# Handing the gated output of a long convolution on in two halves of eight channels

## Chip, cores and metric

One core of one Trainium2 chip. The metric is the device time of one execution in microseconds (us), lower is better. Engines are named as the profile names them: PE is TensorE (PEld its weight loads), DVE is VectorE, ACT is ScalarE, POOL is GpSimd, SP is SyncE, which here issues most transfers. Lines are those of the kernel before.

## What is computed

A layer with two branches over 4096 tokens of 256 channels, `x + attn(xn) + ffn(xn)` with `xn` the layer norm of `x`. The part that matters here is the first branch, two causal convolutions of 128 taps per channel, each followed by a gate:

```python
proj = (layernorm(xn) @ W_in + b_in)          # v, x1 and x2, 256 channels each
y = v
for kern, xi in ((k0, x1), (k1, x2)):
    y = fft_conv(y, kern, T) * xi             # along the tokens, channel by channel
out = xn + y @ W_out + b_out
```

The second branch is `(silu(xn @ wg.T) * (xn @ wu.T)) @ wd.T` with 768 hidden channels.

## The kernel before

A convolution of one channel is four small matmuls against a band matrix made of its taps: two for the block of 128 tokens itself, two for the block before. Every source is kept as two float16 parts, a high one (rounded) and a low one (the difference), so that products keep nearly float32 precision; `e` or index 0 is the high part, 1 the low one.

The work runs over NG = 16 groups `G` of CG = 16 channels. In each group TensorE does, in this order (`body`, line 534): the first convolution, v = 0 (`conv_channel`, line 494, one channel at a time), then a projection of later channels (`project_beside`, line 482), then the second convolution, v = 1. A step of the FFN is dealt out between the channels of each of the three (`ffn_part`, line 424), so three FFN steps go with each group. In the last two groups nothing is left to project, and in the first convolutions of groups 14 and 15 and the second of group 15 two channels at a time run ahead of each FFN part (`convolve_ahead`, line 473).

Each group's 16 channels lie in two PSUM banks of CH = 8 channels, half `h` = 0 and 1. After the first convolution each half goes: ScalarE copies the low part out of PSUM (`copy_lo`, line 696), VectorE adds it to the high part into `y1f` (`add_halves`, line 995), GpSimd multiplies by x1 (`gate_1`, line 1288, one instruction for each half). Then come the two steps that the change touches, each one instruction for all 16 channels, 512 elements in each partition: ScalarE rounds the scaled `y1f` to float16 (`round_y1`, line 704, instruction at line 708), and VectorE computes the low part (`split_y1`, line 1003, instruction at line 1005, a scalar_tensor_tensor with `y1f` and the rounded half as inputs, both in SBUF). TensorE's second convolution waits for both ahead of its first channel:

```python
if v == 1 and i == 0:
    pe.wait_ge(y1h_ready, G + 1)
    pe.wait_ge(y1l_ready, G + 1)
```

After the second convolution `copy_lo` and `add_halves` come again for each half, and GpSimd gates with x2 (`gate_2`, line 1295).

Each engine has its own queue, written out by hand in program order; semaphores join them. Around the change the queues are:

- ScalarE (line 717): `silu`, `copy_lo` of both halves, `round_h` of an FFN step, `round_y1`, then `silu` and `round_h` of the next FFN step, `round_v` (line 652), and so on. In groups 14 and 15 `round_y1` comes ahead of `round_h`.
- VectorE (line 1050): `add_halves`, `hidden` (line 977, the FFN's product), `add_halves`, in odd groups from 3 on `fold` (line 987, two instructions), `split_h` (line 983), `split_y1`, then `scale_bank` (line 832, takes a projected PSUM bank out), `hidden`, `scale_bank`, `split_h`, `add_halves` of the second convolution, `hidden`, `split_h`, `add_halves`. In groups 14 and 15 `split_y1` comes ahead of `split_h`.
- GpSimd (line 1301): two or three `residual` (line 1232, two instructions each), `gate_1` for both halves, `add_x1_bias` for the next group (line 1223, instruction at line 1230), then `add_bias` (line 1187, instruction at line 1195) and `split_v` (line 1197, instruction at line 1201) twice each for the channels just projected, then `gate_2` for both halves.

The first convolution of an even group waits for `split_v` of the two groups before (`vl_ready`), and each half of a convolution waits until `add_halves` has emptied its PSUM bank (`c_added`). SyncE loads the band matrices of the next group as soon as TensorE is done with the same half of this one (`conv_mm`, line 287).

Of the kernel before, what the change touches and what calls it, by code (L numbers as in the profile page):

```python
# [8 lines left out]
ACT = mybir.ActivationFunctionType  # L9
# [8 lines left out]
def hyena_ffn_kernel(nc, x, W_in, b_in, k0, k1, gamma, beta, W_out, b_out, w_gate, w_up, w_down, out):  # L18
# [15 lines left out]
    CH = CG // 2  # L34
# [38 lines left out]
    Y1_SCALE = 0.5 / (TOP * K * KTOP)  # L73
# [6 lines left out]
    with ExitStack() as ctx:  # L80
# [3 lines left out]
        def sem(name):  # L84
            return ctx.enter_context(nc.semaphore(name))
# [40 lines left out]
        y1f = ybuf[:, 0:2 * D].rearrange("p (c b) -> p c b", b=NB)  # L126
        y1hl = ybuf[:, 2 * D:4 * D].bitcast(F16).rearrange("p (e c b) -> p e c b", e=2, b=NB)
# [6 lines left out]
        def borrow(name, flat, n):  # L134
# [64 lines left out]
        conv_mm = [sem(f"conv_mm{i}") for i in range(2)]  # L199
        lo_copied, c_added, y1_ready, y1h_ready, y1l_ready, y2_ready = (  # L200
            sem("lo_copied"), sem("c_added"), sem("y1_ready"), sem("y1h_ready"), sem("y1l_ready"), sem("y2_ready"))
# [42 lines left out]
        def banks_of(G):  # L244

            return None if G >= NG - 2 else NPB * (G // 2 + 1) + 2 * (G % 2)
# [51 lines left out]
        def _(pe):  # L298
            def mm(o, w, m, start, stop):
                return nc.tensor.matmul(o, w, m, start=start, stop=stop, skip_group_check=True)  # L300
# [26 lines left out]
            def x1_evicted(j):  # L327

                if X1[j] == "A":
                    pe.wait_ge(x1a_ready, nth(X1, j, "A"))  # L330
                else:
                    pe.wait_ge(x1v_ready, nth(X1, j, "V"))
# [161 lines left out]
            def conv_channel(G, v, i):  # L494

                r, g = divmod(G, 2)
                if i % CH == 0:
                    pe.wait_ge(band_loaded[v][i // CH], 16 * (G + 1))
                if v == 0 and i == 0:
                    if g == 0:  # L500
                        pe.wait_ge(vh_ready, NPB * (r + 1))
                        pe.wait_ge(vl_ready, NPB * (r + 1))
                    if G == 0:
                        x1_evicted(NB // 2 - 2)
                        x1_evicted(NB // 2 - 1)
                if v == 1 and i == 0:
                    pe.wait_ge(y1h_ready, G + 1)
                    pe.wait_ge(y1l_ready, G + 1)
                half_unit = 4 * G + 2 * v + i // CH
                if i % CH == 0 and half_unit >= 2:  # L510
                    pe.wait_ge(c_added, half_unit - 1)
                src = vhl[:, r % 2, :, g * CG + i, :] if v == 0 else y1hl[:, :, i, :]

                o = bank_c[i // CH][:, (i % CH) * 2 * NB:(i % CH + 1) * 2 * NB].rearrange("p (e b) -> p e b", e=2)
                T0 = [bands[:, v, i, f, (1 - v) * P:(2 - v) * P] for f in range(2)]
                T1 = [bands[:, v, i, f, v * P:(v + 1) * P] for f in range(2)]
                mm(o, T0[0], src, True, False)
                mm(o[:, :, 1:NB], T1[0], src[:, :, 0:NB - 1], False, False)
                mm(o[:, 0, 1:NB], T1[1], src[:, 0, 0:NB - 1], False, False)
                last = mm(o[:, 0, :], T0[1], src[:, 0, :], False, True)  # L520
                if i % CH == CH - 1:
                    last.then_inc(conv_mm[v], 1)
# [84 lines left out]
        def _(act):  # L607
# [44 lines left out]
            def round_v(n):  # L652
                r, m = divmod(n, NPB)
                act.wait_ge(vx_ready, n + 1)
                nc.scalar.copy(vhl[:, r % 2, 0, :, PB * m:PB * (m + 1)], vx[:, r % 2, 0, :, PB * m:PB * (m + 1)]).then_inc(vh_ready, 1)  # L655
# [40 lines left out]
            def copy_lo(G, v, h):  # L696

                act.wait_ge(conv_mm[v], 2 * G + h + 1)
                if 4 * G + 2 * v >= 2:
                    act.wait_ge(c_added, 4 * G + 2 * v + h - 1)  # L700
                o = bank_c[h][:, :].rearrange("p (c e b) -> p e c b", e=2, b=NB)
                nc.scalar.copy(conv_lo[:, h, :, :], o[:, 1, :, :]).then_inc(lo_copied, 1)  # L702

            def round_y1(G):
                act.wait_ge(y1_ready, 2 * (G + 1))
                if G > 0:
                    act.wait_ge(conv_mm[1], 2 * G)
                nc.scalar.activation(y1hl[:, 0, :, :], y1f[:, :, :], ACT.Copy, scale=Y1_SCALE).then_inc(y1h_ready, 1)  # L708

            act.wait_ge(ffn_consts, 1)  # L710
            act.wait_ge(kpad_stored, 16 * 5)
            def ffn(n, ops):
                for op in ops:
                    if n >= 0:
                        op(n)

            for G in range(NG):
                n = SG * G - LATE
                if G < NG - 2:
                    ffn(n, [silu])  # L720
                    copy_lo(G, 0, 0)
                else:
                    copy_lo(G, 0, 0)
                    ffn(n, [silu])
                copy_lo(G, 0, 1)
                if G < NG - 2:
                    ffn(n, [round_h])
                    round_y1(G)
                else:
                    round_y1(G)  # L730
                    ffn(n, [round_h])
                ffn(n + 1, [silu, round_h])
                if banks_of(G) is not None:
                    round_v(banks_of(G))
                if G < NG - 1:
                    silu(n + 2)
                    copy_lo(G, 1, 0)
                else:
                    copy_lo(G, 1, 0)
                    silu(n + 2)  # L740
                if banks_of(G) is not None:
                    round_v(banks_of(G) + 1)
                if G < NG - 1:
                    round_h(n + 2)
                    copy_lo(G, 1, 1)
                else:
                    copy_lo(G, 1, 1)
                    round_h(n + 2)
# [27 lines left out]
        def _(dve):  # L776
            chain = [0]

            def link(ins):

                chain[0] += 1
                ins.then_inc(dve_chain, 1)
                dve.wait_ge(dve_chain, chain[0])
# [216 lines left out]
                o = bank_c[h][:, :].rearrange("p (c e b) -> p e c b", e=2, b=NB)  # L1000
                nc.vector.tensor_tensor(y1f[:, h * CH:(h + 1) * CH, :], o[:, 0, :, :], conv_lo[:, h, :, :], ALU.add).then_inc(c_added, 1)  # L1001

            def split_y1(G):
                dve.wait_ge(y1h_ready, G + 1)
                nc.vector.scalar_tensor_tensor(out=y1hl[:, 1, :, :], in0=y1f[:, :, :], scalar=Y1_SCALE, in1=y1hl[:, 0, :, :],  # L1005
                                               op0=ALU.mult, op1=ALU.subtract).then_inc(y1l_ready, 1)

            def token_max(G):
# [41 lines left out]
            for G in range(NG):  # L1050
                n = SG * G - LATE

                if G == NG - 2:
                    diagonal_of_maxima()
                if G == NG - 1:
                    link(token_max(G - 1))
                elif G > 0:
                    token_max(G - 1)
                add_halves(G, 0, 0)
                if G < NG - 2:  # L1060
                    if n >= 0:
                        hidden(n)
                    add_halves(G, 0, 1)
                else:
                    add_halves(G, 0, 1)
                    hidden(n)

                if G >= 3 and G % 2 == 1:
                    fold((G - 3) // 2)
                if G < NG - 2:  # L1070
                    if n >= 0:
                        split_h(n)
                    split_y1(G)
                else:
                    split_y1(G)
                    split_h(n)

                if banks_of(G) is not None:
                    scale_bank(banks_of(G))
                if n + 1 >= 0:  # L1080
                    hidden(n + 1)
                if banks_of(G) is not None:
                    scale_bank(banks_of(G) + 1)
                if n + 1 >= 0:
                    split_h(n + 1)
                if G == NG - 8:
                    output_scales()
                if G == NG - 6:
                    output_weights()
                if G == NG - 4:  # L1090
                    output_maxima()
                if G == NG - 2:
                    scale_output_weights()
                if G == NG - 1:
                    split_output_weights()
                    nc.vector.tensor_reduce(earlier, ymax[:, 0:NG - 1, :].rearrange("p g b -> p b g"), AX.X, ALU.max)

                add_halves(G, 1, 0)
                if G < NG - 1:
                    hidden(n + 2)  # L1100
                    split_h(n + 2)
                    add_halves(G, 1, 1)
                else:
                    add_halves(G, 1, 1)
                    hidden(n + 2)
# [232 lines left out]
```

## Time and profile before

| | |
|---|---|
| median of 3 runs | 339.22 us (339.11 to 339.55) |
| the profiled execution | 339.5 us, span from first to last instruction 336.4 us |
| PE busy | 304.7 us, 91% of the span |
| DVE busy | 248.3 us, 74% |
| POOL busy | 213.2 us, 63% |
| ACT busy | 178.1 us, 53% |
| TensorE's mean granted clock | 0.981 |

Times in the rows below are microseconds from the span's start, durations in us unless marked ns. A row of the timeline is one instruction, or several of one kind that follow each other (x2); the bracket at its end tells how long the engine sat idle before it and which instruction released it. A duration runs from the instruction's issue to its last write, so two instructions on one engine overlap a little.

### The profile page before, as it was taken

Reading aid. Unit: us, or ns where it says so; the run is one execution under the profiler, and the core shown is the slowest. Engines: PE = TensorE matmul, PEld = TensorE weight load, DVE = VectorE, ACT = ScalarE, POOL = GpSimd, SP = SyncE. Lnnn points to the kernel's source line nnn. Section 1 sums busy time; section 2 is a strip of 40 time slices with the busy share of each in tenths; the row PEclk is TensorE's granted clock in tenths of the full one; section 3 lists DMA queues with packets and bytes.
Section 4 is the critical chain, followed back from the end, with each engine's and each line's share of the span. In section 5 each row is a group of like instructions: output and inputs, shape, how many; then the busy total and the mean of one; then the engine's idle time right before and its main releaser. Section 6 shows DMA issues by size and latency. Waiting matters only on the chain.

```text
span 336.4 us, 11840 instructions
## 1 busy us (share of the span) xinstructions
PE 304.7 (91%) x4945; PEld 238.0 (71%) x4945; DVE 248.3 (74%) x512; ACT 178.1 (53%) x373; POOL 213.2 (63%) x292
## 2 busy tenths in 40 slices
PE   0859898988899999999999999999999999989993
PEld 0348677976667777787777877777777867558982
DVE  2689999864485775695576679678666777979994
ACT  3737996744343544434444444453544534479991
POOL 6799879267878888677785868867777662200000
PEclk9967999999999999999999999999999999999998
DMA  7992043167869678796787868778687888101345
GB/s 225 343 365 67 7 146 165 38 249 272 351 220 380 229 289 311 262 376 218 329 304 275 366 229 336 276 282 348 241 362 256 299 351 312 46 0 65 126 149 168
DMA packets 21505, 81.01 MB, mean 241 GB/s; under 512 B 1478, under 2 KB 12618, under 8 KB 13258
## 3 DMA queue, kind: packets, MB, share of 16 engines
q1 hardware_dynamic: 19458, 77.47, 62.2%
q0 software_dynamic: 1840, 2.36, 2.4%
q8 instruction: 41, 0.67, 0.8%
q10 hardware_dynamic: 152, 0.40, 0.5%
q14 instruction: 14, 0.11, 0.1%
HBM read 75.50 MB, written 4.72 MB: 238 GB/s over the span
## 4 chain that ended last, share of the span: by engine, by line
PE 48%; DVE 20%; ACT 11%; POOL 10%; issue 7%; DMA 2%; POOLq 0%; DVEq 0%; SPq 0%; ACTq 0%
PE bank_c L300 13%; PE bank_p L300 9%; PE bank_u L300 8%; PE bank_g L300 8%; PE bank_d L300 8%; ACT vx L764 3%; DVE hhl L985 3%; ACT vx L756 3%; DVE sgh L980 3%; POOL ybuf L1292 2%; POOL res L1235 2%; DMA bands<-in_L_attn_W_in 2%; ACT hhl L694 2%; POOL res L1236 2%; DVE stats L796 2%
## 5 line engine op out<-in xcount | busy, mean ns | idle before, releaser
L300 PE MATMUL bank_d<-wd,hhl 128*128 128x256 f16 x384 | 84.3, 271 | 0.3 <-DVE hhl L985 0.2
L300 PEld LDWEIGHTS bank_p<-wq,xT 128*128 128x128 f16 x1536 | 70.6, 99 | 17.0 <-issue 2.8
L300 PE MATMUL bank_p<-wq,xT 128*128 128x64 f16 x1536 | 80.0, 194 | 2.6 <-DVE wq L877 2.6
L300 PEld LDWEIGHTS bank_c<-ybuf,bands 128*128 128x128 f16 x1024 | 51.4, 96 | 21.6 <-issue 5.0
L300 PE MATMUL bank_u<-xT,wgu 128*128 128x512 f16 x192 | 66.2, 378 | 0.4 <-DVE sgh L980 0.4
L300 PE MATMUL bank_g<-xT,wgu 128*128 128x512 f16 x192 | 66.2, 377 | 0.0
L300 PE MATMUL bank_c<-ybuf,bands 128*128 128x64 f16 (+3 forms) x1024 | 60.2, 184 | 4.3 <-DVE ybuf L1005 4.3
L300 PEld LDWEIGHTS bank_c<-vhl,bands 128*128 128x128 f16 x1024 | 49.0, 96 | 18.8 <-issue 3.5
L300 PE MATMUL bank_c<-vhl,bands 128*128 128x64 f16 (+3 forms) x1024 | 57.3, 184 | 2.4 <-DVE x1y L824 1.2
L694 ACT CAST hhl<-sgh 128x512 f16<-128x512 f32 x48 | 29.7, 619 | 47.3 <-DVE sgh L980 47.3
L1195 POOL TENSOR_TENSOR vx<-vx,bias 128x512 f32<-128x512 f32 x32 | 37.8, 1183 | 25.8 <-DVE vx L837 25.8
L985 DVE TENSOR_TENSOR hhl<-sgh,hhl 128x512 f16<-128x512 f32 x48 | 39.9, 832 | 13.5 <-ACT hhl L694 12.5
L1298 POOL TENSOR_TENSOR x1y<-ybuf,vx 128x256 f32<-128x256 f32 x32 | 23.3, 728 | 30.3 <-DVE ybuf L1001 30.3
L702 ACT COPY xr<-bank_c 128x256 f32<-128x256 f32 x64 | 23.7, 371 | 35.0 <-PE bank_c L300 34.9
L1001 DVE TENSOR_TENSOR ybuf<-bank_c,xr 128x256 f32<-128x256 f32 x64 | 26.7, 419 | 20.4 <-ACT xr L702 20.2
L688 ACT ACTIVATE sgh<-bank_g,cst 128x512 f32<-128x512 f32 x48 | 32.7, 682 | 15.2 <-PE bank_g L300 15.1
L300 PEld LDWEIGHTS bank_d<-wd,hhl 128*128 128x128 f16 x384 | 36.9, 97 | 2.8 <-issue 1.1
L980 DVE SCALAR_TENSOR_TENSOR sgh<-bank_u,cst,sgh 128x512 f32<-128x512 f32 x48 | 35.5, 739 | 0.0
L1201 POOL TENSOR_TENSOR vhl<-vx,vhl 128x256 f16<-128x256 f32 x32 | 23.2, 731 | 10.7 <-ACT vhl L655 10.7
L1005 DVE SCALAR_TENSOR_TENSOR ybuf<-ybuf 128x512 f16<-128x512 f32 x16 | 14.0, 875 | 18.6 <-ACT ybuf L708 18.4
L300 PE MATMUL bank_c<-wq,xr 128*128 128x256 f16 x192 | 26.7, 277 | 0.3 <-DVE xr L830 0.2
L1292 POOL TENSOR_TENSOR ybuf<-ybuf,x1y 128x256 f32<-128x256 f32 x32 | 25.4, 814 | 1.6 <-DVE ybuf L1001 1.6
(191 smaller groups left out, 553.2 us busy)
## 6 DMA issues: line engine op xcount, KB each, us to landing
bands<-taps_seq SPq DMA_DIRECT2D x64, 1024.0 KB, 8.1
out<-res SPq DMA_DIRECT2D x8, 512.0 KB, 3.0
res<-in_L_attn_x SPq DMA_DIRECT2D x3, 1024.0 KB, 16.2
res<-in_L_attn_x SPq DMA_DIRECT2D x2, 512.0 KB, 6.1
bands<-in_L_attn_W_in SPq DMA_DIRECT2D x1, 768.0 KB, 6.5
bands<-in_L_ffn_w_gate POOLq DMA_DIRECT2D x1, 768.0 KB, 11.0
bands<-in_L_ffn_w_up POOLq DMA_DIRECT2D x1, 768.0 KB, 14.0
vx<-in_L_ffn_w_down POOLq DMA_DIRECT2D x1, 768.0 KB, 16.0
```

Of the source, the lines that this page charges most:

```text
L300: return nc.tensor.matmul(o, w, m, start=start, stop=stop, skip_group_check=True)
L688: nc.scalar.activation(sgh[:, n % 2, :], bank_g[:, :], ACT.Silu, scale=c(C_GS)).then_inc(sg_ready, 1)
L694: nc.scalar.copy(hhl[:, n % 3, 0, :], sgh[:, n % 2, :]).then_inc(hh_ready, 1)
L702: nc.scalar.copy(conv_lo[:, h, :, :], o[:, 1, :, :]).then_inc(lo_copied, 1)
L980: nc.vector.scalar_tensor_tensor(out=sgh[:, n % 2, :], in0=bank_u[:, :], scalar=c(C_HS), in1=sgh[:, n % 2, :], op0=ALU.mult, op1=ALU.mult) ...
L985: nc.vector.tensor_tensor(hhl[:, n % 3, 1, :], sgh[:, n % 2, :], hhl[:, n % 3, 0, :], ALU.subtract).then_inc(hl_ready, 1)
L1001: nc.vector.tensor_tensor(y1f[:, h * CH:(h + 1) * CH, :], o[:, 0, :, :], conv_lo[:, h, :, :], ALU.add).then_inc(c_added, 1)
L1005: nc.vector.scalar_tensor_tensor(out=y1hl[:, 1, :, :], in0=y1f[:, :, :], scalar=Y1_SCALE, in1=y1hl[:, 0, :, :], op0=ALU.mult, op1=ALU.subt ...
L1195: nc.gpsimd.tensor_tensor(tile, tile, off, ALU.add).then_inc(vx_ready, 1)
L1201: nc.gpsimd.tensor_tensor(vhl[:, r % 2, 1, :, blocks], vx[:, r % 2, 0, :, blocks], vhl[:, r % 2, 0, :, blocks], ALU.subtract).then_inc(vl_ ...
L1292: nc.gpsimd.tensor_tensor(y1f[:, chans, :], y1f[:, chans, :], x1y2[:, G * CG + h * CH:G * CG + (h + 1) * CH, :], ALU.mult).then_inc(y1_rea ...
L1298: nc.gpsimd.tensor_tensor(x1y2[:, G * CG + h * CH:G * CG + (h + 1) * CH, :], y1f[:, h * CH:(h + 1) * CH, :], vx[:, r % 2, 1, g * CG + h * ...
```

## The change

`round_y1` and `split_y1` take a half `h` and do eight channels, 256 elements in each partition, in each call; both are called twice in a row at the place where they were called once. The waits follow: `round_y1(G, h)` waits for `gate_1(G, h)` alone and for TensorE being done with the same half of the group before, `split_y1(G, h)` for its rounded half, and TensorE waits for a half ahead of channels 0 and 8 instead of for both ahead of channel 0. The order of everything else stays.

```diff
@@ conv_channel @@
-                if v == 1 and i == 0:
-                    pe.wait_ge(y1h_ready, G + 1)
-                    pe.wait_ge(y1l_ready, G + 1)
+                if v == 1 and i % CH == 0:
+                    pe.wait_ge(y1h_ready, 2 * G + i // CH + 1)
+                    pe.wait_ge(y1l_ready, 2 * G + i // CH + 1)
@@ ScalarE @@
-            def round_y1(G):
-                act.wait_ge(y1_ready, 2 * (G + 1))
+            def round_y1(G, h):
+                chans = slice(h * CH, (h + 1) * CH)
+                act.wait_ge(y1_ready, 2 * G + h + 1)
                 if G > 0:
-                    act.wait_ge(conv_mm[1], 2 * G)
-                nc.scalar.activation(y1hl[:, 0, :, :], y1f[:, :, :], ACT.Copy, scale=Y1_SCALE).then_inc(y1h_ready, 1)
+                    act.wait_ge(conv_mm[1], 2 * (G - 1) + h + 1)
+                nc.scalar.activation(y1hl[:, 0, chans, :], y1f[:, chans, :], ACT.Copy, scale=Y1_SCALE).then_inc(y1h_ready, 1)
...
-                    round_y1(G)
+                    round_y1(G, 0)
+                    round_y1(G, 1)
@@ VectorE @@
-            def split_y1(G):
-                dve.wait_ge(y1h_ready, G + 1)
-                nc.vector.scalar_tensor_tensor(out=y1hl[:, 1, :, :], in0=y1f[:, :, :], scalar=Y1_SCALE, in1=y1hl[:, 0, :, :],
+            def split_y1(G, h):
+                chans = slice(h * CH, (h + 1) * CH)
+                dve.wait_ge(y1h_ready, 2 * G + h + 1)
+                nc.vector.scalar_tensor_tensor(out=y1hl[:, 1, chans, :], in0=y1f[:, chans, :], scalar=Y1_SCALE, in1=y1hl[:, 0, chans, :],
                                                op0=ALU.mult, op1=ALU.subtract).then_inc(y1l_ready, 1)
...
-                    split_y1(G)
+                    split_y1(G, 0)
+                    split_y1(G, 1)
```

## Rows read from the trace of the kernel before

**Rows 1.** The page, chain that ended last, shares of the span by engine.

```profile
PE 48%; DVE 20%; ACT 11%; POOL 10%; issue 7%; DMA 2%; POOLq 0%; DVEq 0%; SPq 0%; ACTq 0%
```

**Rows 2.** Timeline, PE: starts of convolutions in groups 0 to 4 and 14.

```profile
78.68 0.26 PE L300 MATMUL bank_c<-ybuf,bands 128*128 128x64 f16 x4 [1.39 <-DVE ybuf L1005]
...
93.01 0.26 PE L300 MATMUL bank_c<-ybuf,bands 128*128 128x64 f16 x4 [1.76 <-DVE ybuf L1005]
...
97.73 0.26 PE L300 MATMUL bank_c<-vhl,bands 128*128 128x64 f16 x4 [0.22 <-POOL vhl L1201]
...
122.11 0.26 PE L300 MATMUL bank_c<-ybuf,bands 128*128 128x64 f16 x4 [0.34 <-DVE ybuf L1005]
...
126.83 0.26 PE L300 MATMUL bank_c<-vhl,bands 128*128 128x64 f16 x4 [0.22 <-POOL vhl L1201]
...
136.56 0.26 PE L300 MATMUL bank_c<-ybuf,bands 128*128 128x64 f16 x4
...
276.39 0.26 PE L300 MATMUL bank_c<-ybuf,bands 128*128 128x64 f16 x4 [0.78 <-DVE ybuf L1005]
```

**Rows 3.** Chain of waits that ended last, group 1: start, us, what.

```profile
92.67 0.68 DVE vx L837
...
94.70 1.32 DVE hhl L985
...
99.11 0.73 POOL x1y L1298
```

**Rows 4.** Timeline, POOL, ACT and DVE, group 1.

```profile
89.78 1.42 POOL L1292 TENSOR_TENSOR ybuf<-ybuf,x1y 128x256 f32<-128x256 f32 x2
91.16 1.05 POOL L1230 TENSOR_TENSOR x1y<-x1y,bias 128x512 f32<-128x512 f32 x1
...
91.23 0.63 ACT L708 ACTIVATE ybuf<-ybuf 128x512 f16<-128x512 f32 x1 [3.25 <-POOL ybuf L1292]
...
91.90 0.85 DVE L1005 SCALAR_TENSOR_TENSOR ybuf<-ybuf 128x512 f16<-128x512 f32 x1 [3.15 <-ACT ybuf L708]
```

**Rows 5.** Timeline, POOL and DVE, group 1, some 3 us later.

```profile
94.69 1.07 POOL L1195 TENSOR_TENSOR vx<-vx,bias 128x512 f32<-128x512 f32 x1 [0.17 <-DVE vx L837]
95.71 1.76 POOL L1201 TENSOR_TENSOR vhl<-vx,vhl 128x256 f16<-128x256 f32 x2
...
94.70 1.60 DVE L985 TENSOR_TENSOR hhl<-sgh,hhl 128x512 f16<-128x512 f32 x1
```

**Rows 6.** Timeline, DVE and POOL, group 9.

```profile
204.51 1.02 DVE L985 TENSOR_TENSOR hhl<-sgh,hhl 128x512 f16<-128x512 f32 x1
205.68 1.31 DVE L1005 SCALAR_TENSOR_TENSOR ybuf<-ybuf 128x512 f16<-128x512 f32 x1
...
204.93 1.51 POOL L1230 TENSOR_TENSOR x1y<-x1y,bias 128x512 f32<-128x512 f32 x1
```

**Rows 7.** Groups of instructions by form: shapes, count, busy us, mean ns, idle before.

```profile
L980 DVE SCALAR_TENSOR_TENSOR sgh<-bank_u,cst,sgh 128x512 f32<-128x512 f32 x48 | 35.5, 739 | 0.0
...
L655 ACT CAST vhl<-vx 128x256 f16<-128x256 f32 x32 | 12.9, 404 | 2.7 <-POOL vx L1195 2.7
...
L1130 DVE SCALAR_TENSOR_TENSOR res<-bank_d,lns,res 128x256 f32<-128x256 f32 x16 | 7.5, 474 | 0.0
```

**Rows 8.** Timeline, PE and DVE: first convolution of group 15, then its split_y1.

```profile
280.29 0.42 DVE L1001 TENSOR_TENSOR ybuf<-bank_c,xr 128x256 f32<-128x256 f32 x1
...
280.86 0.37 PE L300 MATMUL bank_c<-vhl,bands 128*128 128x64 f16 x8
...
287.66 0.68 DVE L1005 SCALAR_TENSOR_TENSOR ybuf<-ybuf 128x512 f16<-128x512 f32 x1
288.26 0.68 DVE L985 TENSOR_TENSOR hhl<-sgh,hhl 128x512 f16<-128x512 f32 x1
```

**Rows 9.** Timeline, POOL and PE, start of group 10.

```profile
209.95 1.76 POOL L1201 TENSOR_TENSOR vhl<-vx,vhl 128x256 f16<-128x256 f32 x2
...
211.97 0.26 PE L300 MATMUL bank_c<-vhl,bands 128*128 128x64 f16 x4
```

More of the change, by code:

```diff
@@ L727, in _ @@
                     ffn(n, [round_h])
-                    round_y1(G)
-                else:
-                    round_y1(G)
+                    round_y1(G, 0)
+                    round_y1(G, 1)
+                else:
+                    round_y1(G, 0)
+                    round_y1(G, 1)
                     ffn(n, [round_h])
@@ L1072, in _ @@
                         split_h(n)
-                    split_y1(G)
-                else:
-                    split_y1(G)
+                    split_y1(G, 0)
+                    split_y1(G, 1)
+                else:
+                    split_y1(G, 0)
+                    split_y1(G, 1)
                     split_h(n)
```

## The prediction

> **What bounds the kernel now.** I read the page first. The chain that ended last lies on TensorE for 48% of the span, on VectorE for 20%, and on ScalarE and GpSimd for about a tenth each [rows 1]: TensorE is the main bound, but other engines hold the end for long stretches. The next question is what TensorE waits for at the place of the change, the start of the second convolution. The timeline of TensorE answers it: it waits for line 1005 (`split_y1`) in four of sixteen groups, in group 0 for 1.39 us, in group 1 for 1.76, in group 3 for 0.34 and in group 14 for 0.78, 4.27 us together [rows 2]. From group 4 to 13 it does not wait there; group 4's second convolution starts with no idle time shown, though it passes four semaphore waits [rows 2]. So at most some 4.3 us are to be had, a little over 1%, and only in groups 0, 1, 3 and 14.
>
> Whether that time stays gained depends on who holds TensorE up next. In groups 2 and 4 the first convolution waits too, for GpSimd's `split_v` (line 1201) [rows 2]. The chain of waits shows where that comes from: in group 1 it leaves TensorE after `split_y1` and runs `scale_bank` (92.67), hidden, `split_h` (94.70), then GpSimd's `gate_2` (99.11), the residuals and the next `gate_1` [rows 3]. In groups 0 to 3 the real loop is VectorE, ScalarE and GpSimd handing on to each other, with `gate_1`, `round_y1` and `split_y1` as links, and TensorE is pulled along. **So what counts is not when the first half of y1 is ready, but when VectorE is done with the second half** and can start `scale_bank`.
>
> **Who holds split_y1.** In group 1 `gate_1` runs twice from 89.78 to 91.20, `add_x1_bias` (line 1230) from 91.16 to 92.21, `round_y1` from 91.23 to 91.86, and `split_y1` is issued at 91.90 but ends at 92.75 [rows 4]. It takes 0.85 us there and 0.68 in group 15, where no `add_x1_bias` runs [rows 8]. 92.75 is 0.54 us after the GpSimd instruction's end, twice the 0.265 us by which 256 elements lengthen such an instruction [rows 7]. I read this as exclusion: a VectorE instruction with two SBUF inputs stands still while GpSimd's is running, then streams. It works the other way round too: in group 9 `split_h`, issued first at 204.51, ends at 205.53, and `add_x1_bias`, from 204.93, takes 1.51 instead of 1.05 us and ends at 206.44, 0.91 later; `split_y1`, waiting since 205.68, ends 0.55 after that [rows 6]. And a waiting VectorE instruction goes ahead of GpSimd's next one: `split_h` at 94.70 waits out `add_bias` (94.69 to 95.76) and ends 0.54 later at 96.30, while line 1201, already started at 95.71, stands behind it, two of them taking 1.76 us [rows 5].
>
> **The change, part by part.** *Price of a half.* A ScalarE conversion of 256 elements takes 0.40 us (line 655) against 0.63 for `round_y1` whole [rows 4, 7]. For VectorE, scalar_tensor_tensor of 512 elements takes 739 ns and of 256 takes 474, so 256 elements are 0.265 us [rows 7]: a half of `split_y1` takes about 0.68 - 0.27 = 0.41 us free, and 0.55 - 0.27 = 0.28 behind a GpSimd instruction. Back to back, `split_y1` gives way to the next instruction after 0.60 us [rows 8]; two halves need 2 x (0.60 - 0.265) = 0.67, so 0.07 more.
>
> *Group 1, the pattern of groups 0 to 3 and 14.* The first `gate_1` ends at 89.78 + 0.71 = 90.49. ScalarE's first half then runs 90.52 to 90.92 and VectorE's is issued at 90.96, during the second `gate_1`, which ends at 91.20. It is the waiting one, so it goes next and ends at 91.20 + 0.28 = 91.48. TensorE starts 0.26 after VectorE's end (92.75 to 93.01 now), so at 91.74 instead of 93.01: **1.27 us earlier**. But `add_x1_bias` is pushed behind this half and ends at 91.48 + 0.91 = 92.39. VectorE's second half, issued near 91.7, waits for that and ends at 92.67 instead of 92.75: **the loop gains only some 0.08 us**, say 0.07. TensorE does not feel the late second half: it is ready 0.93 us after the first, and eight channels of four matmuls at 0.26 us take 2.1 us without their FFN matmuls [rows 2].
>
> *What happens to TensorE's 1.27 us.* It arrives early at group 2's and group 4's first convolution and waits there for `split_v`, which comes as late as VectorE's chain makes it. Four links of 0.07 give TensorE 0.28 us at group 4. From there TensorE runs without waiting for y1 and keeps that.
>
> *Groups 4 to 13.* The extra 0.07 us of VectorE and some 0.17 of ScalarE per group lie beside TensorE's work. If that cover is gone, each group costs 0.07. One place is bare: in group 9 line 1201 ends at 211.71 and TensorE starts at 211.97, the same 0.26 us hand-over [rows 9]. I charge 0.07 there.
>
> *Groups 14 and 15.* Group 14 has the pattern of group 1, but next TensorE waits for VectorE's `add_halves` (280.29, TensorE at 280.86 [rows 8]) in the same chain, so 0.07 of the 0.78 stays. In group 15 there is no `add_x1_bias`, and `split_y1` stands behind `fold` in a VectorE queue that is full: +0.07.
>
> *Nothing charged.* The 32 waits added on TensorE, because four met waits at 136.56 show no idle time [rows 2]; if each stalled, it would show at channel 8. No transfer is added or moved past another; the taps' transfers follow TensorE's halves.
>
> **Sum:** -0.28 + 0.07 - 0.07 + 0.07 = -0.21 us. The profiled execution took 339.5 (span 336.4 and 3.1 around it), so 339.3; it lay 0.3 over the median of 339.22. Against the median: **339.0 us**. The half behind GpSimd is bounded below by its 0.265 of streaming and above by the free 0.41, so a link gains between 0.1 and loses 0.2, and the sum lies between -0.4 and +1.1.
>
> A rule of the Trainium skill weighs against the change: VectorE: DVE Perf Modes, The TRN2 errata, says that SBUF latency is exposed between instructions, so that each extra instruction pays a fixed cost, and advises tiles of at least 512 elements. The Vector Engine (DVE) Microarchitecture Reference, Measured stream behaviour on trn2, puts that cost at about 75 ns; as an estimate from this page, sixteen extra instructions would be 1.2 us if nothing hid them. The rows' 0.07 agrees in size.
>
> **The rivals.**
> *The halves do not exclude GpSimd as the whole did*, or the second slips in before `add_x1_bias`. Then the chain shortens by 0.63 + 0.85 - 0.40 - 0.41 = 0.67 per group, the free prices; with 0.6 in groups 0 and 1, after which TensorE's own pace binds and keeps its other waits (0.34 and 0.22 [rows 2]) and some 0.4 at group 14, this gives about 2.2 us: 337.0. Against it: every `split_y1` beside `add_x1_bias` ends 0.55 after it. Chance 0.13. All 4.27 us (335.0) needs `split_v` early as well: 0.02.
> *The order at the port turns elsewhere.* In group 1 GpSimd is issued 0.01 us ahead of `split_h`, which so takes 1.60 instead of about 0.7 [rows 5]. A small shift turning this in one or two groups saves 0.9 each: 338.1. Against it: both hang on the same `hidden`, so they move together. Chance 0.13.
> *The extra instruction is exposed everywhere (slower).* If ScalarE's half takes over 0.6 us, VectorE's first half misses the gap after `gate_1`, both wait out `add_x1_bias`, and every group's chain is 0.07 longer. In groups 0 to 3, 9, 14 and 15 that is 0.5 us; with the middle groups uncovered it is 16 x 0.07 = 1.1: 340.3. For it: group 9's bare edge. Against it: 0.40 against the 0.6 allowed [rows 4, 7]. Chance 0.13.
>
> **How the numbers follow.** A difference of 0.2% is 0.7 us, about what a measurement of this kernel can tell from none. My forecast, most of the gain handed back, has 0.59, with a range of its own from 338.6 to 339.7. Faster by more than that: 0.13 + 0.13 + 0.02 = 0.28; slower: 0.13. The range to hold it 8 times in 10 reaches into both sides: 337.2 to 340.1.
>
> **What would show it.** Right: TensorE's waits for line 1005 nearly gone, but longer waits for `split_v`, `add_halves` or line 1201 at the first convolutions of groups 1, 2, 4 and 15; `add_x1_bias` at 1.2 to 1.3 us; the second half ending about 1.5 us after the second `gate_1`. Wrong: `scale_bank` in groups 0 to 3 starting half a microsecond sooner after `gate_1`, or `add_x1_bias` unchanged with both halves behind it.

## The result and the profile after

The changed kernel takes 337.41 us in the median of five runs (337.10 to 338.69), against 339.11 (338.51 to 339.55) for five of the kernel before: a ratio of 0.9957 with an interval of 0.9936 to 0.9977. It is 1.7 us faster, where 339.0 had been forecast, most of the gain being handed back.

The page's chain that ended last, after (shares of the span by engine, as [rows 1]):

```profile
PE 55%; DVE 18%; ACT 10%; POOL 7%; issue 6%; DMA 2%; POOLq 0%; DVEq 0%; SPq 0%; ACTq 0%
```

TensorE has a larger share of the chain, GpSimd and VectorE smaller ones. Where TensorE idled ahead of its convolutions is summed up by the groups of instructions: shapes, count, busy us, mean ns, then the idle time just before them and its releasers. First the kernel before, then after; `ybuf` is the source of the second convolution, `vhl` that of the first.

```profile
L300 PE MATMUL bank_c<-vhl,bands 128*128 128x64 f16 (+3 forms) x1024 | 57.3, 184 | 2.4 <-DVE x1y L824 1.2 <-DVE ybuf L1001 0.8 <-POOL vhl L1201 0.4
L300 PE MATMUL bank_c<-ybuf,bands 128*128 128x64 f16 (+3 forms) x1024 | 60.2, 184 | 4.3 <-DVE ybuf L1005 4.3
```

```profile
L300 PE MATMUL bank_c<-vhl,bands 128*128 128x64 f16 (+3 forms) x1024 | 57.3, 184 | 4.3 <-DVE ybuf L1004 1.9 <-DVE x1y L827 1.2 <-POOL vhl L1207 1.1
L300 PE MATMUL bank_c<-ybuf,bands 128*128 128x64 f16 (+3 forms) x1024 | 60.3, 184 | 0.6 <-ACT ybuf L709 0.5
...
L1009 DVE SCALAR_TENSOR_TENSOR ybuf<-ybuf 128x256 f16<-128x256 f32 x32 | 23.2, 739 | 9.5 <-ACT ybuf L709 9.5
```

Ahead of the second convolutions 4.3 us of idle time became 0.6. Ahead of the first ones 2.4 became 4.3: `add_halves` (line 1004 now) holds TensorE for 1.9 us instead of 0.8, `split_v` (line 1207 now) for 1.1 instead of 0.4. So half of the 3.7 us came back at the next convolution already. A busy column can mislead: VectorE's halves count 23.2 us, where the 16 whole ones (mean 875 ns) counted 14.0, as an instruction that stands behind GpSimd's counts as busy: in group 1 the second half counts 0.99 us (below), behind `add_x1_bias`.

The timeline of TensorE, after, where it waited in groups 1, 2, 4, 14 and 15:

```profile
83.00 0.26 PE L300 MATMUL bank_c<-vhl,bands 128*128 128x64 f16 x4 [0.96 <-DVE ybuf L1004]
...
92.51 0.26 PE L300 MATMUL bank_c<-ybuf,bands 128*128 128x64 f16 x4 [0.48 <-ACT ybuf L709]
...
93.05 0.39 PE L300 MATMUL bank_g<-xT,wgu 128*128 128x512 f16 x1 [0.28 <-ACT sgh L688]
...
98.41 0.26 PE L300 MATMUL bank_c<-vhl,bands 128*128 128x64 f16 x4 [0.55 <-POOL vhl L1207]
...
127.36 0.26 PE L300 MATMUL bank_c<-vhl,bands 128*128 128x64 f16 x4 [0.55 <-POOL vhl L1207]
...
276.70 0.39 PE L300 MATMUL bank_g<-xT,wgu 128*128 128x512 f16 x1 [0.46 <-ACT sgh L688]
...
283.67 0.37 PE L300 MATMUL bank_c<-vhl,bands 128*128 128x64 f16 x8 [0.48 <-DVE ybuf L1004]
```

Beside [rows 2]: 1.39 and 1.76 us in groups 0 and 1 became nothing and 0.48, and 0.22 twice became 0.55 twice, with a new wait for `silu` (0.28) half a microsecond after the start in group 1. The timeline of GpSimd, ScalarE and VectorE in group 1, after, answers to [rows 4]:

```profile
90.56 1.42 POOL L1298 TENSOR_TENSOR ybuf<-ybuf,x1y 128x256 f32<-128x256 f32 x2
91.93 1.23 POOL L1236 TENSOR_TENSOR x1y<-x1y,bias 128x512 f32<-128x512 f32 x1
...
91.31 0.42 ACT L709 ACTIVATE ybuf<-ybuf 128x256 f16<-128x256 f32 x1 [2.55 <-POOL ybuf L1298]
...
92.00 0.42 ACT L709 ACTIVATE ybuf<-ybuf 128x256 f16<-128x256 f32 x1 [0.27 <-POOL ybuf L1298]
...
91.76 0.49 DVE L1009 SCALAR_TENSOR_TENSOR ybuf<-ybuf 128x256 f16<-128x256 f32 x1 [2.25 <-ACT ybuf L709]
92.45 0.99 DVE L1009 SCALAR_TENSOR_TENSOR ybuf<-ybuf 128x256 f16<-128x256 f32 x1 [0.20 <-ACT ybuf L709]
```

The second `gate_1` ends at 91.98, VectorE's first half at 92.25, `add_x1_bias` at 93.16, the second half at 93.44. TensorE starts at 92.51, 0.26 after the first half; the bracket names ScalarE only because its second half (to 92.42) was the last to arrive by the profile. I call the time from the end of the second `gate_1` to the end of VectorE's split **the link**: it was 1.55 us [rows 4] and is 1.46. The next link hangs on it: from the start of `gate_1` to the end of `split_v` it was 7.69 us in groups 1 and 2 (89.78 to 97.47 in group 1 [rows 4, 5]) and is 7.60 and 7.59.

So inside the span only some 0.4 us should have gone. The rest needed another place, and the run list has it: the time of an execution less its span. The first gate started at 76.48 in the profiled execution of after, 1.0 later than before; nothing up to there is in the change, and that execution was the longest of five.

| | before, 5 runs | after, 5 runs |
|---|---|---|
| time of the profiled execution, its span | 339.5, 336.4 | 338.69, 336.8 |
| the stretch, first `gate_1` to the second half of group 15's first convolution | 207.76 | 207.19 |
| time less span, profiled execution | 3.1 | 1.89 |

### The profile page after: what moved, and what is told of

It reads as the page before. It is cut to its first block, busy times and chain, and to the rows that moved or that the text cites. A ratio compares the mean times of both kernels' runs of the same rounds, so it can differ in the third digit from the quotient of the medians.

```text
span 336.8 us, 11903 instructions
## 1 busy us (share of the span) xinstructions
PE 308.6 (92%) x4945; PEld 240.1 (71%) x4945; DVE 258.0 (77%) x528; ACT 181.3 (54%) x389; POOL 214.0 (64%) x292
## 4 chain that ended last, share of the span: by engine, by line
PE 55%; DVE 18%; ACT 10%; POOL 7%; issue 6%; DMA 2%; POOLq 0%; DVEq 0%; SPq 0%; ACTq 0%
PE bank_c L300 13%; PE bank_p L300 13%; PE bank_u L300 9%; PE bank_d L300 9%; PE bank_g L300 9%; ACT vx L767 3%; ACT vx L759 3%; DVE sgh L983 2%; DMA bands<-in_L_attn_W_in 2%; DVE hhl L988 2%; DVE xT L819 2%; DVE stats L799 2%; DVE vx L840 1%; POOL ybuf L1298 1%; POOL res L1241 1%
## 5 line engine op out<-in xcount | busy, mean ns | idle before, releaser
L988 DVE TENSOR_TENSOR hhl<-sgh,hhl 128x512 f16<-128x512 f32 x48 | 40.7, 849 | 13.6 <-ACT hhl L694 12.7
L1304 POOL TENSOR_TENSOR x1y<-ybuf,vx 128x256 f32<-128x256 f32 x32 | 23.2, 728 | 30.1 <-DVE ybuf L1004 30.1
L1009 DVE SCALAR_TENSOR_TENSOR ybuf<-ybuf 128x256 f16<-128x256 f32 x32 | 23.2, 739 | 9.5 <-ACT ybuf L709 9.5
```

Of the source, the lines that this page charges most:

```text
L988: nc.vector.tensor_tensor(hhl[:, n % 3, 1, :], sgh[:, n % 2, :], hhl[:, n % 3, 0, :], ALU.subtract).then_inc(hl_ready, 1)
L1009: nc.vector.scalar_tensor_tensor(out=y1hl[:, 1, chans, :], in0=y1f[:, chans, :], scalar=Y1_SCALE, in1=y1hl[:, 0, chans, :], op0=ALU.mult, ...
L1304: nc.gpsimd.tensor_tensor(x1y2[:, G * CG + h * CH:G * CG + (h + 1) * CH, :], y1f[:, h * CH:(h + 1) * CH, :], vx[:, r % 2, 1, g * CG + h * ...
```

## The experiments

Each set of runs shared its own runs of the kernel before; "outside" below is an execution's time less its span. In all the runs of before whose span is listed it lies between 2.5 and 3.4 us. "The stretch" is the time from the first `gate_1` to the second half of group 15's first convolution, as in the table, and "a turn" the time from one group's first `gate_1` to the next group's. In the expectations of the later runs, theories C, D and E say that the time outside goes by the code length of VectorE, ScalarE and TensorE.

**Twice the same kernels.** No edit in either.

> The kernel before, unchanged. It measures how far two sets of runs of one program lie apart, and how much of the time lies ahead of the first group and outside the span. In the two profiles so far the stretch from the first gate 1 (group 0) to the first convolution of group 15 took 205.39 us before and 204.83 after, 0.56 less, while the medians lie 1.7 us apart. Theory A (the change is worth 0.5 to 0.6 us in the groups, the rest of the 1.7 is the start of the program and what lies around the span, which vary from execution to execution): ratio to the kernel before within 0.998 to 1.002, and a span plus surroundings that differ from the first profile by up to 1 us. Theory B (the program before is always about 1.2 us longer outside its span): again some 3.1 us between device time and span.

Measured: 338.54 us, ratio 0.9984 (0.9966 to 1.0002); median span 335.8 against 336.3 of its twin in the same set; outside 2.56 to 3.12. Identical kernels differ by half a microsecond in median span, so a difference of 0.4 there shows nothing by itself. The ratio is as in theory A, the time outside as in theory B.

> The changed kernel, unchanged, on the same chip as the others of this set. Theory A: 0.5 to 0.8 us faster than before, ratio 0.998, the stretch from the first gate 1 to the first convolution of group 15 again near 204.8 us. Theory B: 1.5 to 1.9 us faster, ratio 0.995, with about 1.9 us between device time and span.

Measured: 337.73, ratio 0.9951 (0.9930 to 0.9973), 1.56 faster than before's 339.29. Median span 335.9 against 336.3, outside 1.77 to 1.94 (median 1.83) against 2.56 to 3.40 (median 2.85). **Of the 1.56 us, 1.0 lies outside the span**, and there the ranges don't touch. The link repeats: 1.47 against 1.55 in the copy of before. From the first `gate_1` to group 4's first convolution it is 50.97 (50.88 in the first profile of after) against 51.32 and 51.36: 0.35 to 0.48 us over four links. The whole stretch shows less: 207.61 against 207.51 in the copy of before. One turn makes that, group 6's, with 14.07 and 14.51 us in the two profiles of after and 14.26 and 14.07 in those of before, for a reason that I did not find. Without it the stretch is 193.12 and 193.10 after, 193.50 and 193.44 before.

**GpSimd lets both halves pass.** After, with `add_x1_bias` held back:

```diff
+                    pool.wait_ge(y1l_ready, 2 * (G + 1))
                     add_x1_bias(G + 1)
```

> The changed kernel, and GpSimd waits for both halves of split_y1 before it starts the next group's add_x1_bias, so that no GpSimd instruction runs beside the second half. My theory (the port that VectorE and GpSimd share takes the gain of the second half): the second half takes 0.4 instead of 0.99 us, scale_bank of groups 0 to 3 starts 0.5 to 0.6 us sooner after gate 1, and by group 4 TensorE has gained some 2 us more; 1.5 to 2.2 us faster than the changed kernel, near 335.5. Rival (the links after split_y1 hold the loop whatever it takes, or GpSimd's later add_x1_bias pushes add_bias and split_v back by as much): within 0.5 us of the changed kernel.

Measured: **336.17 us**, ratio 0.9898 (0.9872 to 0.9923). The timeline of GpSimd and VectorE in group 1 of this kernel:

```profile
90.08 1.42 POOL L1298 TENSOR_TENSOR ybuf<-ybuf,x1y 128x256 f32<-128x256 f32 x2
92.48 1.05 POOL L1236 TENSOR_TENSOR x1y<-x1y,bias 128x512 f32<-128x512 f32 x1 [0.99 <-DVE ybuf L1009]
93.48 2.55 POOL L1201 TENSOR_TENSOR vx<-vx,bias 128x512 f32<-128x512 f32 x2
96.00 1.29 POOL L1207 TENSOR_TENSOR vhl<-vx,vhl 128x256 f16<-128x256 f32 x2
...
91.97 0.42 DVE L1009 SCALAR_TENSOR_TENSOR ybuf<-ybuf 128x256 f16<-128x256 f32 x1 [0.20 <-ACT ybuf L709]
...
94.35 0.76 DVE L988 TENSOR_TENSOR hhl<-sgh,hhl 128x512 f16<-128x512 f32 x1
```

The second half takes 0.42 instead of 0.99 us and the link is 0.89 (92.39 - 91.50). The rest of the group turns too: `split_h` takes 0.76 instead of the 1.62 in after, as it now gets in between the two `add_bias`, which pay some 0.4 for it (2.55 for two of 1.07). `split_v` ends at 97.29, 7.21 after the start of `gate_1` against 7.60. The stretch from the first gate to group 15 is 206.38. What VectorE's instructions with two SBUF inputs and GpSimd's take in turns here is called the port. This shows its price: without `add_x1_bias` between the halves the link is 0.57 shorter. The gain on the changed kernel, 1.56 us by the two medians, is as expected; by group 4 it is 1.2 to 1.3 us (49.65 from the first `gate_1`, against 50.88 and 50.97), not the 2 that I expected there.

**The same wait without halves.** Before, with GpSimd waiting for the whole split ahead of `add_x1_bias`:

```diff
+                    pool.wait_ge(y1l_ready, G + 1)
                     add_x1_bias(G + 1)
```

> The kernel before, and GpSimd waits for split_y1 before it starts the next group's add_x1_bias. My theory: split_y1 takes 0.68 instead of 0.86 us, so a link gains 0.18 us and four links 0.7; add_bias is not late, as scale_bank is. 0.5 to 1 us faster than before. Rival (only the halves make the port matter): within 0.3 us of before, or slower by the wait.

Measured: 338.73, ratio 0.9993 (0.9973 to 1.0013): no gain, so my expectation missed. The timeline of VectorE, GpSimd and TensorE, group 1:

```profile
91.54 0.69 DVE L1005 SCALAR_TENSOR_TENSOR ybuf<-ybuf 128x512 f16<-128x512 f32 x1 [3.14 <-ACT ybuf L708]
...
92.31 1.05 POOL L1230 TENSOR_TENSOR x1y<-x1y,bias 128x512 f32<-128x512 f32 x1 [1.47 <-DVE ybuf L1005]
93.32 2.55 POOL L1195 TENSOR_TENSOR vx<-vx,bias 128x512 f32<-128x512 f32 x2
95.84 1.29 POOL L1201 TENSOR_TENSOR vhl<-vx,vhl 128x256 f16<-128x256 f32 x2
...
97.39 0.26 PE L300 MATMUL bank_c<-vhl,bands 128*128 128x64 f16 x4 [0.40 <-POOL vhl L1201]
```

The split is freed of the port (0.69 for 0.85 [rows 4]) and the link falls to 1.39, but GpSimd idles 1.47 us and its queue comes later: `split_v` ends 7.71 after the start of `gate_1` (89.42 to 97.13), where it was 7.69. The halves need less than the whole (GpSimd idle 0.99 in the kernel above), and that is why the same wait pays there.

**TensorE's early start taken back.** After, with TensorE waiting for both halves ahead of channel 0:

```diff
-                if v == 1 and i % CH == 0:
-                    pe.wait_ge(y1h_ready, 2 * G + i // CH + 1)
-                    pe.wait_ge(y1l_ready, 2 * G + i // CH + 1)
+                if v == 1 and i == 0:
+                    pe.wait_ge(y1h_ready, 2 * G + 2)
+                    pe.wait_ge(y1l_ready, 2 * G + 2)
```

> The changed kernel, but TensorE waits for both halves ahead of channel 0 again. My theory (an early start of the second convolution is handed back at the next first convolution, since that waits for VectorE's chain): TensorE starts 0.9 us later in groups 0, 1 and 14 and waits that much less afterwards; the stretch from the first gate 1 to the second half of group 15's first convolution (207.76 and 207.51 us in two executions of the kernel before, 207.19 and 207.61 of the changed one) stays between 207.2 and 207.9, and the time within 0.5 us of the changed kernel. Rival (the early start is what the change gives): 1 to 3 us slower than the changed kernel.

Measured: 339.27, ratio 0.9988 (0.9965 to 1.0012). TensorE's timeline in this kernel, groups 1 and 2:

```profile
93.36 0.26 PE L300 MATMUL bank_c<-ybuf,bands 128*128 128x64 f16 x4 [1.69 <-DVE ybuf L1009]
...
98.08 0.26 PE L300 MATMUL bank_c<-vhl,bands 128*128 128x64 f16 x4 [0.22 <-POOL vhl L1207]
```

The wait of 1.69 us is back, and the 0.55 at group 2 is 0.22 again. `split_v` still ends 7.60 after `gate_1`, and the stretch to group 15 is 207.51, against 207.19 and 207.61 in the two profiles of after: over the stretch, TensorE's start 1.2 us earlier is worth nothing that this can show. Up to group 4, where the two profiles of a kernel agree within 0.1, it does show: 51.10 us here, against 50.88 and 50.97 in after and 51.36 and 51.32 in before. The difference from after lies in the turn of group 0: 14.25 here, 14.08 and 14.14 in after, 14.31 and 14.30 in before. TensorE, ScalarE and GpSimd in group 0 of this kernel:

```profile
81.37 0.26 PE L300 MATMUL bank_c<-ybuf,bands 128*128 128x64 f16 x4
...
81.67 0.37 ACT L702 COPY xr<-bank_c 128x256 f32<-128x256 f32 x1
81.94 0.41 ACT L655 CAST vhl<-vx 128x256 f16<-128x256 f32 x1
...
82.42 0.67 POOL L1207 TENSOR_TENSOR vhl<-vx,vhl 128x256 f16<-128x256 f32 x1 [0.17 <-ACT vhl L655]
```

GpSimd in group 0 of after:

```profile
82.10 1.35 POOL L1207 TENSOR_TENSOR vhl<-vx,vhl 128x256 f16<-128x256 f32 x2
```

Here `copy_lo` (line 702) starts as the eighth channel ends, `round_v` (line 655) follows it in ScalarE's queue, and the second `split_v` waits 0.17 us for `round_v`. In after TensorE is early enough that it does not wait. So in group 0 the early start is worth 0.11 to 0.17 us; in the turns of groups 1 to 3 this kernel and after differ by 0.04 at most.

Yet the whole time is 1.5 longer than the 337.73 of after's second set: outside is 2.61 to 3.23 again, by which my "within 0.5" missed. Median spans (336.5 against 336.3 of before) leave some tenths unexplained. All the halves are in this kernel and only TensorE's 16 groups of waits at channel 8 are gone, so those came under suspicion.

**The first half sent behind add_x1_bias.** After, plus:

```diff
+                if h == 0 and G < NG - 1:
+                    dve.wait_ge(x1_biased, G + 2)
```

> The changed kernel, but VectorE's first half waits until the next group's add_x1_bias is done, so both halves stand behind it. My theory (the gap between gate 1 and add_x1_bias is what lets the first half out early): the second half ends some 1.6 us after the second gate 1, 0.1 later than in the changed kernel, TensorE's waits for split_y1 come back with 1 us and more in groups 0 and 1, and the stretch grows by 0.4 to 0.8 us, to 207.8 to 208.3. Rival (the order at the port does not matter): the stretch as in the changed kernel.

Measured: 340.12, ratio 1.0008 (0.9990 to 1.0027), median span 338.3, outside 1.76 to 1.88. VectorE, group 1 of this kernel:

```profile
92.25 0.76 DVE L1011 SCALAR_TENSOR_TENSOR ybuf<-ybuf 128x256 f16<-128x256 f32 x2 [3.56 <-POOL x1y L1238]
```

The link is 1.88 (93.01 - 91.13), 0.33 longer than the whole split's and 0.42 longer than after's; TensorE waits 1.73 us there again. The direction was as expected, the size more: the stretch is 210.09, where 207.8 to 208.3 was expected. In the link, a semaphore's hand-over and two free halves (0.76) come after `add_x1_bias`, where a split already waiting at the port ends 0.54 after it. By group 4 this kernel is 1.1 us behind before (52.49 against 51.36 from the first `gate_1`); to this the turns of groups 8, 9 and 14 add 0.20, 0.20 and 0.35 over the copy of before, and that of group 6 the 0.44 that it showed in the copy of after as well. The reasons were not followed.

**Whose code sets the time outside.** Four kernels made from before, each with the code of one engine longer.

```diff
@@ ScalarE in halves, VectorE whole @@
-                    pe.wait_ge(y1h_ready, G + 1)
+                    pe.wait_ge(y1h_ready, 2 * (G + 1))
...
+                    round_y1(G, 0)
+                    round_y1(G, 1)
...
-                dve.wait_ge(y1h_ready, G + 1)
+                dve.wait_ge(y1h_ready, 2 * (G + 1))
@@ 16 small VectorE instructions at the start @@
+            for i in range(16):
+                nc.vector.memset(pad[:, i:i + 1], 0.0)
@@ met waits on TensorE ahead of channel 8; in the fourth kernel i in (4, CH, 12) @@
+                if v == 1 and i == CH:
+                    pe.wait_ge(y1h_ready, G + 1)
+                    pe.wait_ge(y1l_ready, G + 1)
```

> The kernel before, with round_y1 alone in halves: VectorE's split_y1 and TensorE wait for both. In the groups: nothing, since split_y1 waits for add_x1_bias anyway, a stretch of 207.4 to 207.9. Outside the span: the three kernels with halves had 1.8 to 1.9 us between device time and span, the three without 2.5 to 3.4. Theory C (the time outside hangs on where VectorE's code ends, 40,832 bytes in the programs without halves and 41,856 or more in those with): 2.5 to 3.1 us, time as before. Theory D (it hangs on ScalarE's code, 40,000 against 41,984 bytes): 1.8 us, time 0.9 below before.

> The kernel before, with sixteen VectorE memsets of one column in the stretch at the start where VectorE waits idle for the first transfer, so that VectorE's code is as long as in the changed kernel, 41,856 bytes, and nothing in the groups changes. Theory C: 1.8 to 1.9 us between device time and span and 0.9 us faster than before, near 338.2, with the stretch in the groups as before, 207.4 to 207.9. Theory D or the halves themselves: 2.5 to 3.1 us and no faster than before.

> The kernel before, with two waits that are met already ahead of channel 8 of the second convolution, so that TensorE's code is as long as the changed kernel's, 1,309,184 instead of 1,307,136 bytes, and nothing else differs. So far the time outside the span was 1.8 us in all four kernels with the longer TensorE code and 2.6 to 3.1 in all six with the shorter one, whatever VectorE's and ScalarE's code was. Theory E (TensorE's code length sets it): 1.8 us outside the span, the stretch in the groups as before (207.5 to 207.8), the time 0.8 to 1.0 us below before, ratio 0.997. Rival (the halves' work sets it): 2.6 to 3.1 us outside, time as before.

> The kernel before, with met waits ahead of channels 4, 8 and 12 of the second convolution: TensorE's code has 1,313,280 bytes. Theory E as a matter of where the code ends: another value outside the span than 1.8 and 2.6 to 3.1 is possible, and it is the same in all runs of this program. Theory E as longer is better: 1.8 us or less. In the groups nothing, a stretch of 207.5 to 207.8, if met waits cost TensorE nothing; more if they do.

| kernel | TensorE's code, bytes | us | ratio | median span, of before in that set | outside |
|---|---|---|---|---|---|
| ScalarE in halves | 1,307,136 | 339.66 | 1.0006 (0.9985 to 1.0028) | 336.65, 336.30 | 2.61 to 3.17 |
| longer VectorE code | 1,307,136 | 339.10 | 1.0003 (0.9980 to 1.0027) | 336.05, 336.30 | 2.57 to 3.18 |
| waits at channel 8 | 1,309,184 | 338.40 | 0.9969 (0.9946 to 0.9991) | 336.55, 336.50 | 1.77 to 1.91 |
| waits at channels 4, 8, 12 | 1,313,280 | 339.45 | 1.0003 (0.9977 to 1.0030) | 337.60, 336.50 | 1.76 to 1.95 |

Neither ScalarE's halves (link 1.55, as before) nor longer code of VectorE shows an effect. Waits on TensorE that are always met, with no halves anywhere, bring the time outside to 1.77 to 1.91 in all twelve runs and take 0.8 us off the whole. The pages' first lines tell the size of that edit, before and then with the waits:

```profile
span 336.4 us, 11840 instructions
```

```profile
span 336.9 us, 11856 instructions
```

Three times as many waits leave the time outside at 1.8 too: over these three lengths it is a step and no slope. That kernel's median span came out about 1 us longer, for which I found no cause, so that its whole time is no lower than before's; its profiled execution (span 336.4) does not show it. The stretch of the four kernels is 207.63 to 207.99, as in before (207.51 and 207.76) or some 0.2 over it. Over all kernels the split is clean: 1,307,136 bytes (before, its copy, the whole split with GpSimd waiting, TensorE waiting for both, and two above) 2.5 to 3.4 us; 1,309,184 or more (after, its copy, and the others) 1.76 to 1.95. But every kernel with the longer code has waits at channel 8, and no run lengthens TensorE's code elsewhere: length and place are not told apart. Why the time falls, and whether at the start or the end of an execution, stays open: the views of the profile begin and end with the span.

**A better order without a wait.** After, with `add_x1_bias` moved behind `split_v`:

```diff
-                if G < NG - 1:
-                    add_x1_bias(G + 1)
...
+                if G < NG - 1:
+                    add_x1_bias(G + 1)
```

> The changed kernel, with the next group's add_x1_bias moved behind split_v in GpSimd's queue, with no added wait. My theory (the port again): the second half of split_y1 runs free as with the wait, and add_bias and split_v are no longer behind add_x1_bias, so TensorE's wait for split_v at group 2 (0.58 us with the wait) shrinks too: as fast as the kernel whose GpSimd waits, or up to 0.6 us faster, 335.5 to 336.2. Rival (add_x1_bias now stands before gate 2 and meets split_h at the port, in the loop of groups 0 to 3): up to 1 us slower than that kernel, but still faster than the changed one.

Measured: **336.53**, ratio 0.9928 (0.9904 to 0.9952), stretch to group 15 206.18. GpSimd and VectorE in group 1:

```profile
89.11 1.41 POOL L1298 TENSOR_TENSOR ybuf<-ybuf,x1y 128x256 f32<-128x256 f32 x2
...
94.39 1.75 POOL L1207 TENSOR_TENSOR vhl<-vx,vhl 128x256 f16<-128x256 f32 x2
96.11 1.04 POOL L1236 TENSOR_TENSOR x1y<-x1y,bias 128x512 f32<-128x512 f32 x1
...
91.01 0.42 DVE L1009 SCALAR_TENSOR_TENSOR ybuf<-ybuf 128x256 f16<-128x256 f32 x1 [0.20 <-ACT ybuf L709]
...
96.66 1.04 DVE L988 TENSOR_TENSOR hhl<-sgh,hhl 128x512 f16<-128x512 f32 x1 [0.68 <-ACT hhl L694]
```

The link is 0.91 and `split_v` ends 7.03 after `gate_1`. My expectation of 335.5 to 336.2 missed by 0.3, and the rival's price is in the trace: `split_h`, issued at 96.66 during `add_x1_bias` (96.11 to 97.15), takes 1.04 us, where it took 0.72 in before and in after, and the second `gate_2` ends 9.86 after `gate_1`, against 9.59 in the kernel whose GpSimd waits. By group 4 the earlier `split_v` has brought nothing over that kernel: 49.67 us from the first `gate_1` against 49.65.

The two versions, 336.17 and 336.53, ran in different sets with intervals that overlap. Both beat before, with a median span 2.0 and 1.85 below it. Against the copy of after, the first version's interval lies below (0.9923 against 0.9930) and the second's overlaps, though its stretch is 1.0 to 1.4 us shorter than in the two profiles of after. Of the gain on before, 1.1 to 1.6 us lie in the stretch; what follows is 53.1 to 53.2 us long in before, after and these two alike.

## Why the prediction was right and where it was wrong

- **VectorE, not TensorE, sets the pace: shown for groups 1 to 3, wrong in part for group 0.** Without TensorE's early start the turns of groups 1 to 3 stayed within 0.04 us of after's. In group 0, where all of the early start was to be handed back, 0.11 to 0.17 us of it stayed, by way of `copy_lo` and `round_v`.
- **The order at the port: as forecast to some hundredths.** First half 0.27 after `gate_1` (forecast 0.28), TensorE 0.26 after that and 1.28 less idle in group 1 (1.27), `add_x1_bias` 1.23 us (1.2 to 1.3), second half 0.28 after it. The SBUF page of the Trainium skill (SBUF — State Buffer, Who interferes with whom) says that a VectorE instruction with two SBUF inputs contends with a GpSimd instruction that reads SBUF, and that the order of issue decides which of the two blocks; the trace agrees, with the same half at 0.99 or 0.42 us, as `add_x1_bias` is issued ahead of it or behind it.
- **Four links: right mechanism, the size near by luck.** 0.09 a link instead of 0.07, and 0.35 to 0.48 by group 4 instead of 0.28. But the turns do not gain evenly: 0.16 to 0.23 in group 0, where TensorE's early start adds its part, at most 0.02 in group 1, about 0.1 in groups 2 and 3. In group 1 the last residual before the next `gate_1` takes 1.25 and 1.23 us instead of 1.17 and 1.19, which takes back most of what the turn had gained. Without the early start 0.22 to 0.26 is left.
- **The gain handed back: shown**, at `split_v` and `add_halves` as forecast, and at `silu`, which was not: 0.28 in group 1 and 0.46 in group 14.
- **The small terms.** Group 14's 0.07: its turn takes 12.25 and 12.24 us in the two profiles of after, against 12.33 and 12.32. Group 9's 0.07: group 10's first convolution starts 4.41 and 4.44 after group 9's second, against 4.38 and 4.35.
- **Group 15's extra 0.07: seen.** Two halves back to back take 0.75 us (at 288.10) against 0.68 [rows 8]. It does not show in the end of the span.
- **The step that failed: "Nothing charged. The 32 waits added on TensorE", with the 3.1 us around the span carried over as fixed.** In the groups the waits show no cost, as argued: with them alone the stretch is 207.79, as expected. But with them in TensorE's program the time outside the span fell to 1.8 us, also where nothing else was changed: 1.0 of the 1.6 to 1.7 that the change gained. The runs given before the prediction listed span and time of one execution only, so no row could show it; the sum should have kept a bound for it in place of one value.
- **The rivals.** *The halves do not exclude GpSimd*: refuted, the second half took 0.99. *The order elsewhere at the port turns*: not in this change (`split_h` 1.61 to 1.62 in groups 1 to 3, against 1.60 to 1.61), though it did where GpSimd waited. *Exposed everywhere*: refuted, the first half makes the gap. Its price for missing it, 0.07 a group, was far too low where a wait makes it miss: 0.33 a link.
- The time fell at the low edge of the range and outside the likeliest case's own, for a cause that none of the cases held. The range was so wide for other reasons; that it held the time is luck.

## What to carry to other kernels

Halving a link between engines moves the end only if the engine that sets the loop's pace is done earlier; look at when its last piece ends, and at what gets in between the pieces. Where two engines share a port, move the work that nobody waits for out of the gap (here `add_x1_bias`: 1.2 to 1.3 us by group 4, against the changed kernel). What that move gives without the halves was not run: with the whole split and GpSimd waiting, the link was 1.39, with halves 0.89 to 0.91. And compare span and time apart before crediting a gain of a few tenths of a per cent to the schedule.

## What was not expected of the hardware

- The time around the span stepped from 2.5 to 3.4 us down to 1.8 when TensorE's program grew by 2,048 bytes of 1.3 million, with waits that never hold it; a further 4,096 changed nothing more. Longer programs of VectorE (1,024 bytes) and ScalarE (1,984) did not do it.
- Half a microsecond in GpSimd's queue decides whether `split_h` takes 1.62 us, behind a whole `add_bias` that was issued just ahead of it, or 0.76, slipped in between two.
